# Graph stage: ScalarE makes the float16 one-hot rows of three groups in four, VectorE of one in four

**Trace summary.** The page is one execution under the profiler, slowest core; times in us unless marked ns, Lnnn a source line. Parts: engine busy times, 40 slices in busy tenths (PEclk is TensorE's granted clock), DMA queues, the critical chain, the costliest instruction groups (busy, mean ns, idle before and its releaser), DMA issues. The chain is left out here.

```text
span 2880.8 us, 44128 instructions
## 1 busy us (share of the span) xinstructions
PE 2257.8 (78%) x13736; PEld 1868.1 (65%) x13736; DVE 1767.0 (61%) x3045; ACT 1089.4 (38%) x2345; POOL 1038.5 (36%) x1110
## 2 busy tenths in 40 slices
PE   3069788666663996499999995989899879697885
PEld 2059776544442784499999984878699467396771
DVE  7964446399996663566666655667521368444775
ACT  0021211187775332366566651221222312324650
POOL 0377777366664300222222323200000027303654
PEclk9999988899998998699999997999899989799995
DMA  3031134400003221242322514211200010202545
GB/s 124 0 121 49 57 139 152 164 7 8 7 7 147 92 89 59 88 155 72 126 101 84 200 48 139 81 59 44 84 23 15 16 52 30 96 16 89 191 144 190
DMA packets 103181, 242.11 MB, mean 84 GB/s; under 512 B 35801, under 2 KB 40665, under 8 KB 100513
## 3 DMA queue, kind: packets, MB, share of 16 engines
q1 hardware_dynamic: 65840, 150.05, 14.6%
q0 software_dynamic: 37232, 90.62, 10.0%
HBM read 239.67 MB, written 79.56 MB: 111 GB/s over the span
## 5 line engine op out<-in xcount | busy, mean ns | idle before, releaser
L2749 POOL DMA_INDIRECT rec_dram<-rec,rec_place x256 | 273.2, 1067 | 85.7 <-issue 79.1
L690 PE MATMUL graph_psA<-graph_cols,graph_row 128*128 128x512 f16 x384 | 120.4, 397 | 149.3 <-DVE graph_row L663 117.3
L1793 PE MATMUL expertsA__psH<-expertsA__xh,expertsA__w1h 128*128 128x256 f32 x736 | 208.5, 283 | 9.5 <-DVE expertsA__w1l L1733 7.1
L1793 PE MATMUL expertsA__psH<-expertsA__xh,expertsA__w1l 128*128 128x256 f32 x736 | 207.6, 282 | 0.0
L1793 PE MATMUL expertsA__psH<-expertsA__xl,expertsA__w1h 128*128 128x256 f32 x736 | 207.4, 282 | 0.0
L660 DVE TENSOR_SCALAR graph_cols<-graph_number,graph_rec 128x512 f16<-128x512 f16 x384 | 172.1, 466 | 0.0
L599 POOL TENSOR_TENSOR graph_bias<-graph_hot,graph_rec 128x256 f32<-128x256 f16 x192 | 129.9, 677 | 83.7 <-DVE graph_hot L656 51.0
L1805 PE MATMUL expertsA__psY<-expertsA__w2h,expertsA__hh 128*128 128x512 f32 x368 | 147.9, 402 | 5.9 <-issue 5.9
L1793 PEld LDWEIGHTS expertsA__psH<-expertsA__xh,expertsA__w1h 128*128 128x128 f32 x736 | 140.4, 191 | 11.1 <-issue 7.3
L1805 PE MATMUL expertsA__psY<-expertsA__w2l,expertsA__hh 128*128 128x512 f32 x368 | 145.9, 396 | 0.0
L1805 PE MATMUL expertsA__psY<-expertsA__w2h,expertsA__hl 128*128 128x512 f32 x368 | 145.8, 396 | 0.0
(11 more groups left out here) (631 smaller groups left out, 7220.6 us busy)
## 6 DMA issues: line engine op xcount, KB each, us to landing
ys_dram<-expertsA__y SPq DMA_DIRECT2D x23, 512.0 KB, 2.8
ys_dram<-expertsB__y SPq DMA_DIRECT2D x23, 512.0 KB, 2.9
nmean_adj<-adj_dram SPq DMA_DIRECT2D x16, 512.0 KB, 3.5
av_dram<-aproj_av SPq DMA_DIRECT2D x8, 528.0 KB, 3.1
attn_v<-av_dram SPq DMA_DIRECT2D x8, 528.0 KB, 6.9
X<-in_x SPq DMA_DIRECT2D x1, 4096.0 KB, 18.2
rec_dram<-rec,rec_place POOLq DMA_INDIRECT x256
xh_dram<-lin_xh SPq DMA_DIRECT2D x8, 512.0 KB, 2.6
```

Source lines behind the costliest of these rows:

```text
L690: pe.matmul(psA[n][:, :], row16[:, n, i], cols[:, n, i], start=(i == 0), stop=(i == 1))
L1793: mm = pe.matmul(psH[(u * FC + f) % RING][:, 0:BLK], a[:, c, n], b[:, c], start=(c + k == 0), stop=(c == DC - 1 and k == 2))
L2749: pool.indirect_dma_start(out=G.rec_dram, out_offset=bass.IndirectOffsetOnAxis(ap=G.rec_place[:, j:j + 1], axis=0), in_=G.rec[:, j], in_of ...
```

**Old kernel.**

| what | value |
|---|---|
| time, median of 3 runs | 2886.87 us (2883.19 to 2889.04) |
| the profiled execution: its time, and its span | 2882.53 us, 2880.8 us |
| busy in the span: TensorE, VectorE, ScalarE, GpSimd | 78%, 61%, 38%, 36% |
| operations of the graph stage | about 556 to 905 us of the span |
| 650 to 700 us: VectorE, ScalarE, GpSimd, TensorE busy | 50.00, 40.24, 34.06, 30.25 us |
| 650 to 700 us: granted TensorE clock | 1.00 of full speed |

**Reference program.**

```python
# first layer, graph attention
eb = edge_attr @ We + be                              # (E, 8 heads)
attn = attn.at[b_idx, loc_src, loc_dst].add(eb)       # scattered by edge
attn = jax.nn.softmax(attn, axis=2)
...
# second layer
msgs = x[src]
summed = jax.ops.segment_sum(msgs, dst, num_segments=x.shape[0])
deg = jax.ops.segment_sum(jnp.ones_like(dst, dtype=x.dtype), dst, num_segments=x.shape[0])
```

**Patch.** VectorE makes the float16 one-hot rows in the first group of each batch of four instead of in every even group, and ScalarE makes them in the other three. The two semaphores that tell TensorE of a finished row count accordingly. The instructions themselves and all others stay as they are.

```diff
-                if k % 2:
+                if k % 4:
                     act.activation(row16[:, k % RING], far[:, k % 2], ACT.Relu, scale=-1.0, bias=1.0
-                                   ).then_inc(S.row16_odd, 2)
+                                   ).then_inc(S.row16_act, 2 if k % 4 == 1 else 1)
                 act.activation(row[:, k % RING], far[:, k % 2], ACT.Relu, scale=-1.0, bias=1.0).then_inc(S.row_ready, 1)
...
                     dve.tensor_scalar(cols[:, n, i], number16[:, :], rec[:, u, c + i, 9:10], None,
                                       ALU.is_equal).then_inc(S.cols_ready, 1)
-                    if k % 2 == 0:
+                    if k % 4 == 0:
                         dve.tensor_scalar(row16[:, n, i], number16[:, 0:P], rec[:, u, c + i, 8:9], None,
-                                          ALU.is_equal).then_inc(S.row16_even, 1)
+                                          ALU.is_equal).then_inc(S.row16_dve, 2)
...
-                pe.wait_ge(*((S.row16_odd, g + 1 + BASE) if k % 2 else (S.row16_even, g + 2 + BASE)))
+                pe.wait_ge(*((S.row16_act, g + 1 + BASE) if k % 4 else (S.row16_dve, g + 4 + BASE)))
```

More of the change, by code:

```diff
@@ L541, in build_graph @@
         names = ("rec_in0 rec_in1 bias_zero adj_zero numbered hot_ready bucket_ready far_ready row_ready "
-                 "row16_even row16_odd cols_ready bias_ready g_done adj_added sums_out bias_added adj_out "
+                 "row16_dve row16_act cols_ready bias_ready g_done adj_added sums_out bias_added adj_out "
                  "weights_in passed passed_dve").split()
```

**Outcome.** Faster: a run takes 0.89% less time than it did.

The changed kernel takes 2859.88 us (median of four runs, 2855.84 to 2864.47) against 2885.52 us (2883.19 to 2889.04) for the kernel before, run beside it. The ratio is 0.9911, with a 95% interval of 0.9891 to 0.9930: faster by about 25.6 us, and by 20 us at the low end of that interval. The profiled execution has a span of 2859.6 us, 21.2 us less than before.

The account below looks back on a forecast made before the run. VectorE bounds the graph stage and ScalarE ties with it after the change: 1.64 us per group instead of 1.74, 0.10 us times 192 groups, 19 us off 2886.9, later stages unchanged. Predicted 2868 us, range 2856 to 2879 us.

Parts of the forecast that it names:

- That VectorE bounds the stage: Graph stage, 600 to 880 us: runs at VectorE's pace, 1.74 us per group of edges, while ScalarE and TensorE wait.
- VectorE's need, priced at 1.56 to 1.62 us per group: VectorE in the graph stage: spared 0.12 us per group by the median duration, 0.18 us by the mean, from 1.74 us.
- That a stall may move to a neighbour instead of going away: VectorE's float16 rows, 360 ns mean against 236 ns median: stall beside GpSimd may pass to a neighbouring instruction.
- The tie with ScalarE at 1.57 us, and 1.64 us with mutual waiting: Graph stage: ScalarE rises from 1.49 to 1.57 us per group, ties with VectorE; some mutual waiting makes 1.64 us.
- The strongest way to the other side: ScalarE waits for VectorE's heavy group, 1.2 us in each of 48 batches; kernel about 2912 us; slower given 0.05.

**Why the prediction was right, and which term was mis-sized.**

The main cause of the gain: VectorE alone set the pace of the graph stage, before and after the change, and lost half of its float16 row instructions. The loop over the groups fell from 1.732 to 1.617 us per group, 22.0 us in all where the profiled span lost 21.2 us, while VectorE had no idle time before any of its instructions in either kernel. With VectorE's rows taken away alone, and not made by ScalarE either (that kernel leaves out the neighbour counts of those groups), the kernel took 2862.0 us against 2859.9 us for the whole change, where runs of one kernel lie up to 9 us apart: the gain is VectorE's removal, and what ScalarE was given cost nothing that the runs can tell.

**That VectorE bounds the stage, and that the gain comes from there: right.** The forecast of 2868 us, 2856 to 2879 us, held the 2859.9 us. That its middle came within 8 us is partly luck, since the sum has two terms that do not hold, as the next paragraphs tell: a saving priced from durations, and a tie with ScalarE.

**VectorE's need, priced at 1.56 to 1.62 us per group: right, near its upper end.** The prediction took from 1.74 us what two row instructions less in one group of four would spare, 0.12 us by the median duration and 0.18 us by the mean; the saving was 0.115 us, and 1.617 us is what VectorE itself needed, stalls included. But the price was taken from durations (236 ns the median, 360 ns the mean), and these overlap with the next instruction: the shortest time from the start of a row instruction to the next start is 0.16 us. Two unhindered row instructions less in one group of four are 2 x 0.16 / 4 = 0.08 us of VectorE's own time per group; the remaining 0.03 us was stall. So the agreement with the 0.12 us by the median is in part a coincidence: what the median counts of time that overlaps with the next instruction (0.04 us per group) is about as large as the stall that it leaves out (0.03 us). The Trainium skill, in "Perfetto Trace Analysis", section "Optimizing Scalar/DVE Operations", says that profiled latency is longer than the time the engine is busy, because the acknowledgement of the write overlaps with the next instruction; the trace agrees in kind, 0.236 against 0.16 us here.

**That a stall may move to a neighbour instead of going away: right.** About seven tenths of the saving (0.08 of 0.115 us) was own time. The traces with GpSimd's two instructions per group cut to 8 of 128 bias columns (the rest of the edge bias left out) bear this out: there VectorE's rows took 0.168 us per group from start to next start with the old division and 0.082 us with the new, 0.086 us less. The row instructions that stayed became longer in the mean, from 360 to 423 ns with an unchanged median of 236 ns, and the column instruction stayed at 0.39 us from start to start where 0.26 us is possible. With the cut, the row instruction of the new division had a mean of 236 ns and the kernel took 2827.0 us. The Trainium skill, in "SBUF — State Buffer", section "Who interferes with whom", says that a VectorE tensor-scalar in a two-port mode and a GpSimd instruction exclude each other, and that the one that comes later is blocked entirely; the same pair of column instructions at 1.16 us beside GpSimd and 0.60 us without agrees that one engine holds up the other. No view shows the mode, and that the later one waits is not borne out by the starts in the trace: one pair that began 0.16 us behind a GpSimd instruction took 0.60 us, and the GpSimd instruction 1.24 us instead of 0.67 us.

**The tie with ScalarE at 1.57 us, and 1.64 us with mutual waiting: wrong, the mis-sized term.** The prediction held that ScalarE, with the float16 row in three groups of four, would need nearly as long as VectorE, and that the two would then wait for each other. ScalarE's need was worked out from one group of the kernel before, 1.65 us with the float16 row and 1.33 us without, in a stage where ScalarE was not the bound: from its float32 row to its copy of the sums that group took 0.39 us, waiting for TensorE, where a group after the change took 0.30 us. In the trace after the change such groups take 1.58 and 1.19 us, or 1.48 us for three with and one without. With GpSimd's instructions cut to 8 columns, where ScalarE waits for nobody before its sums, the changed kernel ran at 1.445 us per group. So ScalarE had some 0.14 to 0.17 us to spare under VectorE's 1.617 us, and VectorE waited for nobody. Given a float16 row in the fourth group too, into a spare buffer, the kernel took 2856.9 us, not more. Without the tie the prediction's own 0.12 to 0.18 us per group would have made 23 to 35 us, or 2852 to 2864 us; the 0.115 us that was measured makes 22 us over 192 groups, and the median's gain of 25.6 us has an interval of 20 to 31 us.

**The strongest way to the other side, the heavy first group of a batch that ScalarE can't make up for: it did not come.** The prediction put a kernel that went this way at 2912 us. TensorE did wait up to 1.3 us at a time for the rows of that group, no longer than for VectorE's rows before the change, and ScalarE's wait for TensorE before its sums fell from 44.7 us in a stretch of 280 us to 18.5 us in one of 270 us, and VectorE kept busy throughout: making the operands two groups ahead was enough here.

**What to carry to other kernels.**

To move work off a saturated engine, price it on that engine from start to next start, and on the engine that takes it from groups in which that engine really is the bound; a group in which it could wait overstates its need. Where the saturated engine is stalled by a neighbour, ask first what removing the stall is worth: here the division of the rows gained 26 us, while GpSimd's two instructions per group held 73 us (2885.8 to 2812.5 us with them cut to 8 columns and the division of before; 67 us of it in the loop), an upper bound, as part of the work was left out. The best division depends on that: with the stalls gone, the change cost 14.5 us.

**What the runs showed of the hardware.**

The size of the stalls between VectorE and GpSimd was not expected: with GpSimd's instructions cut and the division of before, the loop took 1.381 us per group instead of 1.732 us, though GpSimd had been busy only 34 us of 50. Also not expected was that the sign of the change turns with it: with the cut, the new division took 2827.0 us and the old one 2812.5 us. GpSimd's instructions shrink far less than their columns: cut from 128 columns to 8, its addition still took 292 ns (new division) and 242 ns (old) in the mean, against 486 and 513 ns.
